# Attention projections: own PSUM banks, two rotary products instead of four, normalisation on VectorE, first head group loaded in pieces

## What was changed

The block loops are written out. Each block's rows are normalised by VectorE from its batch statistics, GpSimd giving the root of the variance, one block ahead. The transposes keep banks 0 and 1 to themselves, and the plain products move to banks 5 and 6. The exchanged rotary products are gone: VectorE reads the 64 partitions of one half of the rotary product and writes them, times the signed sine, to the other 64. ScalarE evaluates each GeLU twice, once unrounded and once rounded to the high part. The rounded and remainder parts have two buffers, the sine and cosine tables stay resident for all 2048 positions, and the queries and keys of the first group are loaded in twelve pieces, four behind each of the blocks 5, 6 and 7, with its values as the thirteenth. Buffers lie differently in on-chip memory for that. The core of the diff, without declarations and host side:

```diff
-            def b_sync(b, n, at_b, at_n):
...
+            def store_parts(v):
+                b, n = v // NQB, v % NQB
+                sp.wait_ge(sbm["l"], 4 * v + 4)
                 for a in range(4):
                     dst = (q_d, k_d)[a % 2]
                     for r in range(2):
-                        sp.dma_start(dst[r, bass.ds(b * E + (a // 2) * P, P), bass.ds(col, BLK)],
-                                     part[:, a, r, :].bitcast(F32)).then_inc(b_out, 16)
+                        row = b * E + (a // 2) * P
+                        sp.dma_start(dst[r, row:row + P, n * BLK:(n + 1) * BLK],
+                                     part[:, v % 2, a, r, :].bitcast(F32)).then_inc(b_out[v % 2], 16)
+
+            def store_v(v):
+                b, n = v // NQB, v % NQB
+                sp.wait_ge(sbm["v"], TPB * v + TPB)
+                for g in range(GB):
+                    sp.dma_start(v_d[b * GB + g, :, n * TPB:(n + 1) * TPB, :],
+                                 vt[:, :, g * HG:(g + 1) * HG, :].rearrange("p t h w -> p t (h w)")
+                                 ).then_inc(b_vout, 16)
 
...
             ones(0)
-            for b in range(B):
-                b_sync(b, 0, b - 1, NQB - 1)
-                with sp.Fori(1, NQB - 1) as n:
-                    b_sync(b, n, b, n - 1)
-                b_sync(b, NQB - 1, b, NQB - 2)
-            store_parts(B - 1, NQB - 1, NBLK - 1)
-
+            for n in range(NQB):
+                sp.dma_start(cos_s[:, n * BLK:(n + 1) * BLK], cos_t[:, n * BLK:(n + 1) * BLK]).then_inc(b_table[n], 16)
+                sp.dma_start(sin_s[:, n * BLK:(n + 1) * BLK], sin_t[:, n * BLK:(n + 1) * BLK]).then_inc(b_table[n], 16)
+                if n == 0:
+                    sp.wait_ge(sbm["xn"], TPB)
+                    load_x1(BLK)
+            for v in range(NBLK):
+                if v >= 1:
+                    store_parts(v - 1)
+                if v + 2 < NBLK:
+                    sp.wait_ge(sbm["xn"], TPB * v + 2 * TPB)
+                    load_x1((v + 2) * BLK)
+                if v == NQB + 1:
+                    for r in range(2):
+                        sp.wait_ge(b_out[r], 16 * 8 * 2)
+                if v > NQB:
+                    for k in range(4 * (v - NQB - 1), 4 * (v - NQB)):
+                        load_part(0, 0, k)
+                store_v(v)
+            store_parts(NBLK - 1)
+            load_part(0, 0, LOADS)
...
+            def rstds(v):
+                pool.wait_ge(sbm["mean"], TPB * v + TPB)
+                pool.tensor_tensor(b_vare[:, :], b_mv[:, v % 2, :, 1], eps_s[:, :], ALU.add).then_inc(sbm["eps"], 1)
+                pool.wait_ge(sbm["eps"], v + 1)
+                pool.tensor_tensor(b_mv[:, v % 2, :, 1], b_vare[:, :], neg_half[:, :], ALU.pow).then_inc(sbm["rstd"], 1)
+
+            def lower_parts(v):
+                for a in range(4):
+                    pool.wait_ge(sbm["h"], 4 * v + a + 1)
+                    pool.tensor_tensor(part[:, v % 2, a, 1, :], gel[:, a, :], part[:, v % 2, a, 0, :].bitcast(F32),
+                                       ALU.subtract).then_inc(sbm["l"], 1)
+
+            rstds(0)
...
+            for v in range(NBLK):
+                if v + 1 < NBLK:
+                    pool.wait_ge(sbm["rstd"], v + 1)
+                    rstds(v + 1)
                 for z in range(2):
-                    pool.wait_ge(sbm["by"], 4 * v + 2 * z + 6)
+                    pool.wait_ge(sbm["by"], 6 * v + 3 * z + 3)
+                    if v >= 1:
+                        pool.wait_ge(sbm["h"], 4 * (v - 1) + 3 + z)
                     pool.tensor_tensor(turned[:, z, :], by_cos[:, z, :], by_sin[:, z, :],
                                        ALU.add).then_inc(sbm["turned"], 1)
-
-            pool.sem_inc(sbm["l"], 4)
-            b_pool(0, False, True)
-            with pool.Fori(1, NBLK - 1) as v:
-                b_pool(v, True, True)
-            b_pool(NBLK - 1, True, False)
-            rests(NBLK - 1)
+                lower_parts(v)
...
-            def b_scalar(v, more):
+
+            def gelu_parts(v, a, src, bias):
+                r = v % 2
+                if v >= 1:
+                    act.wait_ge(sbm["l"], 4 * (v - 1) + a + 1)
+                act.activation(gel[:, a, :], src, ACT.Gelu, bias=bias).then_inc(sbm["gel"], 1)
+                if v >= 2 and a == 0:
+                    act.wait_ge(b_out[r], 16 * 8 * (v // 2))
+                act.activation(part[:, r, a, 0, :], src, ACT.Gelu, bias=bias).then_inc(sbm["h"], 1)
+
+            for v in range(NBLK):
                 act.wait_ge(sbm["cc_mm"], v + 1)
-                act.wait_ge(sbm["v_mm"], TPB * v + TPB)
+                if v >= 1:
+                    act.wait_ge(sbm["v_mm"], TPB * v)
                 act.activation(ccT[:, :], psum[:, 2, :], ACT.Gelu, bias=bcq_s[:, :]).then_inc(sbm["cc"], 1)
-                if more:
-                    normalise(sbm, b_x, 0, TPB, v + 1, v + 1)
-                act.wait_ge(sbm["l"], 4 * v + 4)
                 for z in range(2):
                     act.wait_ge(sbm["plain_mm"], 2 * v + z + 1)
-                    act.activation(gel[:, z, :], psum[:, z, :], ACT.Gelu, bias=bc_s[:, z:z + 1]
-                                   ).then_inc(sbm["gelp"], 1)
+                    gelu_parts(v, z, psum[:, 5 + z, :], bc_s[:, z:z + 1])
                 for z in range(2):
-                    act.wait_ge(sbm["turned"], 2 * v + z + 3)
-                    act.activation(gel[:, 2 + z, :], turned[:, z, :], ACT.Gelu).then_inc(sbm["gelr"], 1)
-
-            normalise(sbm, b_x, 0, TPB, 0, 0)
-            with act.Fori(0, NBLK - 1) as v:
-                b_scalar(v, True)
-            b_scalar(NBLK - 1, False)
+                    act.wait_ge(sbm["turned"], 2 * v + z + 1)
+                    gelu_parts(v, 2 + z, turned[:, z, :], 0.0)
...
-            pe.sem_inc(sbm["rot_mm"], 4)
-            pe.sem_inc(sbm["v_mm"], TPB)
-            with pe.Fori(0, NBLK) as v:
+
+            def turn_block(v):
                 pe.wait_ge(sbm["xn"], TPB * v + TPB)
-                pe.wait_ge(sbm["gelp"], 2 * v + 2)
+                if v >= 1:
+                    pe.wait_ge(sbm["xnT"], v)
                 for k in range(KT):
                     for t in range(TPB):
                         last = pe.transpose(psum[:, k, t * P:(t + 1) * P], xn[:, t, k * P:(k + 1) * P], ident[:, :])
                 last.then_inc(sbm["xn_turned"], 1)
+
+            turn_block(0)
+            for v in range(NBLK):
                 pe.wait_ge(sbm["xnT"], v + 1)
-                pe.wait_ge(sbm["v"], TPB * v + TPB)
+                if v >= 1:
+                    pe.wait_ge(sbm["cc"], v)
                 for k in range(KT):
                     last = pe.matmul(psum[:, 2, :], wcq_s[:, k, :], xnT4[:, k, :], start=(k == 0), stop=(k == KT - 1))
                 last.then_inc(sbm["cc_mm"], 1)
-                pe.wait_ge(sbm["by"], 4 * v + 4)
-                for a in range(4):
+                for z in range(2):
+                    if v >= 1 and z == 0:
+                        pe.wait_ge(sbm["v"], TPB * v)
+                    elif v >= 1:
+                        pe.wait_ge(sbm["by"], 6 * v)
                     for k in range(KT):
-                        last = pe.matmul(psum[:, 3 + a, :], wr4_s[:, k, a, :], xnT4[:, k, :],
+                        last = pe.matmul(psum[:, 3 + z, :], wr_s[:, k, z, :], xnT4[:, k, :],
                                          start=(k == 0), stop=(k == KT - 1))
                     last.then_inc(sbm["rot_mm"], 1)
+                if v + 1 < NBLK:
+                    turn_block(v + 1)
                 pe.wait_ge(sbm["cc"], v + 1)
                 for z in range(2):
-                    pe.matmul(psum[:, z, :], wc2_s[z * DC:(z + 1) * DC, :], ccT[z * DC:(z + 1) * DC, :],
+                    if v >= 1:
+                        pe.wait_ge(sbm["h"], 4 * (v - 1) + z + 1)
+                    pe.matmul(psum[:, 5 + z, :], wc2_s[z * DC:(z + 1) * DC, :], ccT[z * DC:(z + 1) * DC, :],
                               start=True, stop=True).then_inc(sbm["plain_mm"], 1)
+                if v >= 1:
+                    pe.wait_ge(sbm["v"], TPB * v)
                 for t in range(TPB):
-                    bank, c0 = (7, 2)[t // 2], (t % 2) * E
+                    bank, c0 = (7, 3)[t // 2], (t % 2) * E
+                    if t == 2:
+                        pe.wait_ge(sbm["by"], 6 * v + 3)
                     pe.matmul(psum[:, bank, c0:c0 + E], ccT[DC:P, t * P:(t + 1) * P], wv_s[DC:P, :],
                               start=True, stop=True).then_inc(sbm["v_mm"], 1)
 
-            pe.wait_ge(sbm["by"], 4 * NBLK + 4)
-            pe.wait_ge(sbm["v"], TPB * NBLK + TPB)
+            pe.wait_ge(sbm["by"], 6 * NBLK)
+            pe.wait_ge(sbm["h"], 4 * NBLK - 2)
+            pe.wait_ge(sbm["v"], TPB * NBLK)
...
-            def split(w):
-
-                dve.wait_ge(b_out, 16 * 8 * (w + 1))
-                for a in range(4):
-                    if a < 2:
```

(184 more changed lines are left out.)

10 lines of the change are left out of this document (removed).

## The computation

```python
x = x + 0.5 * moe(layernorm(x))         # x: 2 x 2048 x 256, float32
y = layernorm(x)                        # B = 2, S = 2048, E = 256, H = 16, DC = 64, DR = 128
cq  = gelu(y @ wq + bq);  ckv = gelu(y @ wkv + bkv)            # 64 columns each
q_c = cq @ wqc + bqc;     k_c = ckv @ wkc + bkc                # 128 columns each
q_r = rope(y @ wqr + bqr); k_r = rope(y @ wkr + bkr)           # 128 columns each
v = ckv @ wv + bv                                              # 256 columns
# rope(z) = z * cos + concat(-z[64:], z[:64]) * sin
q = gelu(concat(q_c, q_r)); k = gelu(concat(k_c, k_r))
x = x + causal_attention(q, k, v, 16 heads) @ wo + bo
x = x + 0.5 * moe(layernorm(x))
# moe: each token goes through those of 8 experts (256 x 256) whose softmax gate is over 0.5
```

## The kernel as it stood

| What | Before |
|---|---|
| Median of 3 runs | 1448.07 us (1444.69 to 1451.15) |
| The profiled execution: its own time, its span | 1443.98 us, 1441.9 us |
| First ScalarE operation of the projection stage | at 155.35 us |
| First transposes of block 0, of block 1, of block 7 | at 164.21, 183.07, 292.60 us |
| First product of the step that takes maxima | at 335.07 us |
| Busy share of the span: PE, DVE, ACT, POOL | 84%, 70%, 49%, 21% |

### Profiler output for the unedited kernel

One profiled execution on the slowest core, in us unless ns is written; L12 is line 12 of the kernel. 1 busy time (PEld: TensorE's weight loads), 2 busy tenths in 40 slices (PEclk: granted clock), 3 DMA queues, 4 the chain that ended last, 5 costly groups with the idle time before them and its releaser, 6 DMA issues. The chain is left out here.

```text
span 1441.9 us, 24894 instructions
## 1 busy us (share of the span) xinstructions
PE 1216.9 (84%) x7952; PEld 633.7 (44%) x7952; DVE 1003.2 (70%) x2744; ACT 713.7 (49%) x1111; POOL 297.0 (21%) x430
## 2 busy tenths in 40 slices
PE   6648488846899999999999999999999999678476
PEld 5546233423434344444444444444444432447365
DVE  5747154536877888888888888888888870127465
ACT  2212355510165666666666666666666668322121
POOL 5748255540000000000000000000000000245667
PEclk9999788875588999999999999999999999995589
DMA  9266177785170071080080080080070000470264
GB/s 327 54 185 168 46 231 234 221 176 144 18 107 6 5 98 37 2 125 10 2 129 6 2 129 6 3 128 6 12 118 6 5 9 5 130 217 14 72 187 111
DMA packets 114301, 125.67 MB, mean 87 GB/s; under 512 B 50714, under 2 KB 85471, under 8 KB 109896
## 3 DMA queue, kind: packets, MB, share of 16 engines
q1 hardware_dynamic: 105320, 122.39, 37.2%
q0 software_dynamic: 8864, 1.81, 0.6%
HBM read 83.68 MB, written 69.25 MB: 106 GB/s over the span
## 5 line engine op out<-in xcount | busy, mean ns | idle before, releaser
L942 ACT ACTIVATE prob<-psum 128x1024 f32<-128x1024 f32 (+3 forms) x640 | 541.5, 896 | 278.8 <-PE psum L1124 157.8
L1413 DVE TENSOR_REDUCE pmax<-psum 128x1 f32<-128x512 f32 x768 | 488.9, 685 | 52.5 <-PE psum L1102 49.9
L1102 PE MATMUL psum<-ks,qs 48*128 48x512 f32 (+3 forms) x1280 | 462.3, 476 | 48.6 <-DMA ks<-k_d 25.6
L1102 PEld LDWEIGHTS psum<-ks,qs 48*128 48x128 f32 x1280 | 203.2, 194 | 364.2 <-DVE pmax L1413 197.8
L1124 PE MATMUL psum<-qs,ks 50*128 50x512 f32 (+3 forms) x1280 | 317.3, 403 | 12.4 <-ACT prob L942 9.7
L1145 PE MATMUL psum<-prob,vg 128*32 128x512 f32 (+3 forms) x2560 | 309.4, 557 | 0.0
L1415 DVE CUSTOM_DVE_ANT_0 unread_max<-psum,mask_q 128x128 bf16<-128x128 f32 (+3 forms) x512 | 230.7, 486 | 51.2 <-PE psum L1102 49.6
L829 POOL TENSOR_TENSOR mhl<-nmax,mhl 128x16 f32<-128x16 f32 x32 | 7.0, 218 | 869.2 <-DVE mhl L1425 869.2
L1124 PEld LDWEIGHTS psum<-qs,ks 50*128 50x128 f32 x1280 | 164.9, 190 | 41.5 <-ACT prob L942 34.8
L1131 PE MATMUL psum<-mask_k,ident_b 64*128 64x128 bf16 (+1 forms) x1024 | 95.1, 211 | 0.0
L893 ACT CAST xnT<-psum 128x256 fp32r<-128x256 f32 x78 | 29.1, 373 | 131.5 <-PE psum L1030 125.1
(11 more groups left out here) (133 smaller groups left out, 1080.5 us busy)
## 6 DMA issues: line engine op xcount, KB each, us to landing
xs<-xr_d SPq DMA_DIRECT2D x78, 256.5 KB
qs<-q_d SPq DMA_DIRECT2D x48, 256.0 KB, 9.0
ks<-k_d SPq DMA_DIRECT2D x48, 256.0 KB, 18.7
xt<-x_d SPq DMA_DIRECT2D x64, 128.0 KB, 3.5
v_d<-vt SPq DMA_DIRECT2D x32, 256.0 KB, 3.1
q_d<-part SPq DMA_DIRECT2D x32, 256.0 KB, 2.7
k_d<-part SPq DMA_DIRECT2D x32, 256.0 KB, 3.0
vg<-v_d SPq DMA_DIRECT2D x8, 1024.0 KB, 21.4
```

The source lines that it names most:

```text
L942: act.activation(prob[:, n % NPB, 2 * p:2 * p + 2, c0:BLK], psum[:, 2 * p:2 * p + 2, c0:BLK], ACT.Exp, scale=SCALE).then_inc(c_exp, 1)
L1102: pe.matmul(psum[:, shared_bank(slot), 0:width], qs[z][p0:p0 + ROWS, h // 2, q0:q0 + P], ks[z][p0:p0 + ROWS, h // 2, c * BLK:c * BLK + wid ...
L1413: dve.reduce_max(top, psum[:, shared_bank(slot), 0:width], AX_X).then_inc(c_mxread, 1)
```

## On the chip

Faster: a run takes 2.9% less time than it did.

The changed kernel takes 1406.22 us (median of 4, 1402.0 to 1412.67) against 1448.8 us; the ratio is 0.9713, with a 95% interval of 0.9663 to 0.9763. The profiled execution took 1412.67 us, its span is 1410.9 us. Ratios compare fast executions with fast ones: one execution of the last experiment, 1408.46 us, is left out of its ratio, and its trace is read for the projection stage alone.

What follows compares the result with a forecast made beforehand. No engine was taken as full; the order of waits in the projection stage set the pace. Spacings 28 us, start about 5 and end 15 to 20 made about 50 us off 1448: 1397 us, range 1377 to 1418.

Steps and rivals of the forecast that it cites:

- My sum: Whole kernel: shorter block spacings 28 us, start about 5, end some 15 to 20; about 50 us off 1448.
- The end: End of the projections: loading the first group in pieces saves some 15 to 20 of TensorE's 25.57 us wait for keys.
- The start: Before block 0's first transposes: a shorter normalisation ahead of them saves about 5 us.
- The spacing of the blocks: Projection blocks: 14 to 15 us each instead of 18.3; 7 spacings shorter by 4 us, 28 in all.
- the round through GpSimd: Per block: 5.41 us of subtractions, about 3.7 of sums and roots, the next root waiting behind them; about 13 us.
- The rotary passes: TensorE in each block: eight of sixteen rotary passes go, about half of 8.19 us and half the weight loads.
- The slower end: Transfer queue: pieces stall rows and stores three times, 68 us, blocks stay at 18 us, about 1485 us; chance of slower 0.03.

Runs made afterwards that it cites:

- the last experiment: The next block's transposes put back behind the value products, against the changed kernel; 1385.23, 1386.13 and 1395.19 us, ratio 0.9609 to the kernel before on another chip.

## Review

### Why the prediction was right, and which term was off

**The main cause.** The kernel became 2.9% faster (ratio 0.9713) mainly because the first group's keys land earlier: TensorE waited 25.57 us for them before the change and 11.86 after. From the last block's first product to the first product of the step that takes maxima it was 40.0 us before and 21.2 after. With the group loaded in one go again, all else changed, it was 38.8 us, the wait was 29.48, and the kernel was 15.3 us slower (1423.28 against 1407.98 us); so the pieces, issued from block 5 on, gave 17.6 of these 18.8 us. Besides, the blocks follow each other in 16.3 us on average instead of 18.2, which is 13.4 us over seven spacings, and the start gave 3.0 more.

These are 35.3 us by the traces up to the attention; the medians differ by 42.6, and the attention and the stages behind, which the change leaves alone, took between 1101 and 1111 us in two executions of the changed kernel. My sum had about 50 us. With 35.3 us off the 1448 the kernel would be at 1413, near the end of my range of 1377 to 1418; that the median came out at 1406 rests on some 7 us that none of my terms explains, and that much is luck.

**The end: right.** I had put 15 to 20 us on loading the group in pieces. The stage's end became 18.8 us shorter in the trace, and loading the group in one go again cost 15.3 us of the kernel's time. The transfers are the limit there. The DMA share was 1.04 over the changed kernel's wait, and 1.02 over the longer one with the group in one go:

```profile
286.00:315.40 29.40, 0.00 (x0) 0.00 (x0) 1.63 (x5) 2.74 (x6) 6.16 (x5) 0.55 1.02 142
```

**The start: right in kind.** I had 5 us for the shorter normalisation ahead of the first transposes; they came 3.0 us earlier (161.20 against 164.21).

**The spacing of the blocks: the mis-sized term.** I had taken 14 to 15 us per block, 4 us less than before; it measured 16.3, 1.9 less, and 17.1 in the last four. The sums that I made of VectorE (10.5 us; 11.2 measured) and of the round through GpSimd (about 13 us; 13.5 where GpSimd and VectorE in turn were the limit) held. The step that failed was to count TensorE as 9 us at the full clock and 18 at half and to take a value between for its share, without following its order. TensorE issues the next block's transposes right behind the rotary products and everything else behind them. VectorE has 2.28 us of rotary work and 2.42 us of normalisation to do first, so TensorE stands still for 3.2 us in every block; in the last four blocks its granted clock is 0.50 behind that wait, and transposes, plain and value products (1.97, 2.08 and 3.62 us, against 1.04, 1.13 and 1.89 at the full clock) and most of the first product (3.09 against 1.98) all lie on the chain to the next block. With the clock at 0.88 over the block the same work took 13.90 us, with 0.70 it took 17.1.

Three runs show that this wait and the clock behind it are what the estimate missed. With eight passes whose result nothing reads put in the gap, the clock was 1.00, a block took 12.45 us and the kernel 1391.92 us, 16.1 less than the changed kernel on the same chip; the passes take up the wait without shortening it, so the clock alone is worth 4.6 us in a block of 17.1. With the normalisation moved ahead of the rotary work, the transposes no longer wait for that work, a block took 13.5 us at 0.98 and at 0.77 alike, and the kernel 1393.89 us. With the transposes moved back behind the value products, where the kernel before had them, a block took 13.66 us and the ratio to the kernel before, on another chip, was 0.9609 instead of 0.9713 to 0.9725. So the early transposes cost time in this order, although they no longer wait for a GeLU.

Why the half clock lasted some 3 us in one block and some 10 us in the last four, behind the same wait, stays open.

**The rotary passes: wrong as a gain.** I had counted the removal of half the rotary passes, about half of 8.19 us, among what shortens the block. Put back in the gap as idle work they cost nothing; the kernel gained 16.1 us. TensorE's own work was not what the block waited for; its standing still, and the half clock behind it, was.

**What shortened the blocks: argued, not shown.** What gave the 1.9 us per block was not undone alone. The trace before has ScalarE on the chain for most of a block. It is released by a block's first product, and the next block's transposes are released by it:

```profile
171.31 1.28 ACT L914 ACT_TABLE_LOAD   x1 [7.23 <-PE psum L1069]
...
180.16 1.71 ACT L871 ACTIVATE xn<-xc,rstd 128x256 f32<-128x256 f32 x4 [1.67 <-POOL rstd L739]
...
181.77 1.24 ACT L920 ACTIVATE gel<-psum,bc_s 128x512 f32<-128x512 f32 x2
...
204.19:222.37 18.18, 14.88 (x41) 7.18 (x41) 9.23 (x14) 10.75 (x30) 9.50 (x10) 0.88 0.75 236
```

From 171.31 to the next transposes at 183.07, 11.8 of the 18.1 us between two first products, ScalarE loads a table, evaluates one GeLU, normalises, with some 2 us of waits for GpSimd's means and roots, and evaluates the GeLUs that the transposes wait for. It was busy 10.75 us per block, and is 5.2 after. That moving the normalisation away from it brought the gain fits these lines. The passes taken away and the transposes moved forward did not bring it, as the runs above show, each for the changed kernel alone.

**The slower end: it did not come.** I had feared that the pieces would fill the transfer queue ahead of rows and stores, for 1485 us in all. The DMA share did reach 1.04 in block 6, yet blocks at 0.64 and at 1.04 took the same 17.1 us. (68 us for three stalls on top of 1448 make 1516; 1485 comes out with about 31 us taken off again, which I did not write out.)

The Trainium skill ("TensorE: Matmul & The Clock Gate", section "What's actually happening") says of the clock that "the default state is throttled, and activity releases the throttle". The trace agrees: 1.00 in the rotary passes, 0.50 behind the wait of 3.22 us, and 1.00 throughout once that wait was filled. The same page's section "Loop structure matters more than you think" says that the loop nest decides whether matmuls stay warm; moving one VectorE operation, or one TensorE group, did so here: the granted clock of a block became 0.77 to 0.99 and 0.87 in place of 0.70.

### What to carry to other kernels

Follow the engine's order, not its busy sum: a group issued early on an in-order engine holds up everything behind it, so ask what its operands still wait for and whether something ready could go first. Where TensorE stands still in every iteration, price the products behind the wait at both clock levels: here they ran at half behind waits of 3.2 us, for some 3 to 10 us, and at full behind a wait of 2.33 us with the normalisation moved. Taking TensorE work out of that place gave nothing here; it cost 4.6 us in a block of 17.1. Transfers that the next stage waits for first are worth cutting in pieces and issuing under the work before; here that was the largest gain, and the one that a run confirmed.

### What the hardware showed that was not expected

Adding work made the kernel faster: eight passes whose result is never read, 3.60 us of TensorE time per block, took 16.1 us off the kernel and set the clock to 1.00.

VectorE's normalisation of four 128x256 tiles took 1.38 us alone and 2.42 us when GpSimd's 1.26 us sum began 0.05 us after it; in the second case three of the four operations took 0.40 us and one 1.46. The Trainium skill ("GPSIMD Engine Reference", section "Specifications") says that GpSimd's SBUF interfaces are shared with VectorE and names contention with VectorE instructions in a 2-port mode or with two inputs from SBUF; the trace agrees in that the excess, 1.04 us, is close to the sum's length. Whether the normalisation is such an instruction no row shows, and no run moved the sum alone.

The multiply that reads 64 partitions and writes the other 64 took 0.77 us (1.53 for two), against 0.75 for one over 128: moving a half across partitions cost no more than a full operation, but both halves cost two.
